# Self-attention on one core: the four units of query chunk 0 first, then chunks 3, 2 and 1

### What is the reference?

```
x = x + attn(layernorm(x))
# attn, with (B, T) = (1, 2048), H = 16, D = 16
att = einsum('bhqd,bhkd->bhqk', q, k) * D ** -0.5
att = where(causal, att, -inf)
att = softmax(att, axis=-1)
out = einsum('bhqk,bhkd->bhqd', att, v)
x = x + cross_attn(layernorm(x), ctx)
x = x + experts(layernorm(x))
```

### Which lines change?

One line gives the order of the 16 units, and all that follows from it (the woven order, the semaphore counts, the buffers' turns) is worked out from it. Before, (0, 0) came first and (1, 0), (2, 0), (3, 0) came last; after, all four units of chunk 0 come first and (3, 1) is last.

```diff
 def chunk_order():
 
-    return [(0, 0)] + [(g, qc) for qc in (3, 2, 1) for g in range(NG)] + [(1, 0), (2, 0), (3, 0)]
+    return [(g, qc) for qc in (0, 3, 2, 1) for g in range(NG)]
```

### What did one profiled run look like?

The page is one execution under the profiler, slowest core; times in us unless marked ns, Lnnn a source line. Parts: engine busy times, 40 slices in busy tenths (PEclk is TensorE's granted clock), DMA queues, the critical chain, the costliest instruction groups (busy, mean ns, idle before and its releaser), DMA issues. The chain is left out here.

```text
span 1216.8 us, 18378 instructions
## 1 busy us (share of the span) xinstructions
PE 1084.0 (89%) x6617; PEld 630.9 (52%) x6617; DVE 783.6 (64%) x1814; ACT 674.7 (55%) x828; POOL 261.3 (21%) x297
## 2 busy tenths in 40 slices
PE   6889999999999999864799999797549999999997
PEld 4654443444444344354699999695433344343443
DVE  5669898888888888259555565475953344344443
ACT  4641476667766677643233333223137888878884
POOL 0001010011111111344400000215503443444443
PEclk9876699999999999887799999896559999999998
DMA  3000000000000000041100000004455455546542
GB/s 106 1 9 1 1 1 1 2 2 2 2 1 2 1 3 2 2 137 57 46 0 0 0 0 0 11 1 114 99 128 124 105 115 126 125 104 147 113 105 69
DMA packets 24619, 56.71 MB, mean 47 GB/s; under 512 B 4990, under 2 KB 15870, under 8 KB 20350
## 3 DMA queue, kind: packets, MB, share of 16 engines
q1 hardware_dynamic: 24544, 55.74, 18.7%
HBM read 46.02 MB, written 3.15 MB: 40 GB/s over the span
## 5 line engine op out<-in xcount | busy, mean ns | idle before, releaser
L713 ACT ACTIVATE att_prob<-att_banks 128x1024 f32<-128x1024 f32 (+3 forms) x320 | 270.5, 897 | 166.7 <-PE att_banks L671 165.5
L1667 ACT ACTIVATE ffn_hid<-ffn_banks 128x1024 f32<-128x1024 f32 x256 | 243.0, 1028 | 52.0 <-PE ffn_banks L1620 52.0
L735 DVE TENSOR_REDUCE att_pmax<-att_banks 128x1 f32<-128x512 f32 x384 | 242.3, 683 | 26.8 <-PE att_banks L649 25.7
L649 PE MATMUL att_banks<-keep_kst,keep_qst 62*128 62x512 f32 (+3 forms) x640 | 219.3, 482 | 10.9 <-DVE att_pmax L739 3.6
L649 PEld LDWEIGHTS att_banks<-keep_kst,keep_qst 62*128 62x128 f32 x640 | 102.2, 198 | 178.6 <-DVE att_pmax L735 106.5
L1681 DVE SCALAR_TENSOR_TENSOR keep_v<-ffn_banks,keep_b,keep_attn 128x512 f32<-128x512 f32 x128 | 96.1, 751 | 147.6 <-PE ffn_banks L1628 128.1
L1611 POOL TENSOR_TENSOR keep_v<-keep_v 128x512 f32<-128x512 f32 x96 | 123.4, 1286 | 211.7 <-DVE keep_v L1681 207.1
L1620 PE MATMUL ffn_banks<-keep_stack,keep_w 98*128 98x512 f32 x512 | 154.1, 424 | 9.9 <-ACT ffn_hid L1667 6.7
L685 PE MATMUL att_banks<-att_prob,keep_vh 128*32 128x512 f32 (+3 forms) x1280 | 153.9, 555 | 0.1
L671 PE MATMUL att_banks<-keep_qst,keep_kst 64*128 64x512 f32 (+3 forms) x640 | 148.0, 404 | 5.5 <-ACT att_prob L713 5.4
L640 POOL TENSOR_SCALAR_AFFINE_SELECT att_prob<-att_prob 128x256 f32<-128x256 f32 x128 | 51.3, 406 | 459.1 <-ACT att_prob L713 457.8
(11 more groups left out here) (225 smaller groups left out, 1566.8 us busy)
## 6 DMA issues: line engine op xcount, KB each, us to landing
keep_attn<-scratch_gates SPq DMA_DIRECT2D x128, 256.0 KB, 4.7
keep_stack<-route_th SPq DMA_DIRECT2D x32, 128.0 KB, 2.4
keep_attn<-in_x SPq DMA_DIRECT2D x4, 512.0 KB, 7.7
keep_x<-in_x SPq DMA_DIRECT2D x4, 512.0 KB, 7.6
keep_stack<-route_tl SPq DMA_DIRECT2D x16, 128.0 KB, 2.3
out<-keep_x SPq DMA_DIRECT2D x4, 512.0 KB, 6.3
keep_wf<-in_ctx SPq DMA_DIRECT2D x1, 1664.0 KB, 7.2
keep_wf<-in_ctxT SPq DMA_DIRECT2D x1, 1602.0 KB, 9.9
```

What stands on the lines that cost most here:

```text
L649: return pe.matmul(banks[:, bank, 0:width], qst[rows, at(query(g, h, qb * P), P)], kst[rows, at(key(g, h, c * CH), width)], start=True, st ...
L713: act.activation(prob[:, k % plan.SLOTS, heads, off:CH], banks[:, 2 * pair:2 * pair + 2, off:CH], ACT.Exp, scale=SCALE).then_inc(exp_done, 1)
L735: return dve.tensor_reduce(out, banks[:, bank, 0:width], AX.X, ALU.max)
L1667: act.activation(hid[:, first:first + len(own), :], banks[:, A + UB * (j % AS):A + UB * (j % AS) + len(own), :], ACT.Gelu).then_inc(gelu_d ...
```

### How fast was the old version?

| | us |
|---|---|
| median of three runs | 1213.73 |
| the profiled execution | 1218.63 |
| its span | 1216.8 |
| self-attention in the span | about 77 to 525 |
| TensorE busy | 1084.0 (89%) |
| VectorE busy | 783.6 (64%) |
| ScalarE busy | 674.7 (55%) |
| GpSimd busy | 261.3 (21%) |

### What was expected?

Self-attention was taken as bound by TensorE in steady state. The terms summed to between 0.5 us faster and 4.5 us slower; against that stood an unsized gain of up to 10 us, and the forecast was 1212 us, between 1199 and 1226.

### Faster or slower?

The kernel needs nearly the same time, 0.38% more.

| | before | after |
|---|---|---|
| median of 19 runs, us | 1211.17 | 1216.57 |
| ratio after to before, 95% interval | | 1.0038, [1.0027, 1.0049] |
| the profiled execution, us | 1218.63 | 1217.58 |
| its span, us | 1216.8 | 1215.8 |
| attention, from its first matmul to its last copied output (L721), us | 446.4 | 448.3 |

The kernel became slower by 0.38%, that is by 3.3 to 5.9 us (the interval times 1211.17). The profiled execution of the kernel before was well above its median, so the two spans can't be subtracted; attention is compared by landmarks inside it.

A forecast was written before the change was run, and what follows sets the result against it.

The forecast's parts named there:

- 3 x 8.8 = 26 us of tail: End of attention: the three short chunk 0 units, about 8.8 us each, cost 26 us there before the change.
- The last chunk 1 unit without maxima beside it: New tail: with no maxima to fill its waits, this unit's some 18 us cost 3.5 us by the tail's idle share.
- 22 to 27 us of scoring: Front: three units' scoring takes 22 us of TensorE at about 7.5 us each, or 27 us at clock 0.84.
- The sum of these terms: Front against tail in attention: between 0.5 us faster and 4.5 us slower, before the unsized gain.
- the dearer front of the sum: Front: scoring of the three units at the clock of 0.84 seen there, 27 us.
- a gain I can't size: Front: scoring falling behind chunk 0 maxima would fill TensorE's slow stretch under VectorE's long one, up to 10 us.
- The way to a slower time: Mixed front stays at half clock, some 15 us more, 1228 us; chance of slower by over 0.5%: 0.26.
- 37 us of work: Front: the three short units' work, said to take some 15 us more if the clock stays at half.

### Why the prediction missed

The kernel became slower by 0.38% (1211.17 to 1216.57 us in the medians, 3.3 to 5.9 us by the interval of the ratio); the forecast was 1212 us, called about as fast as before and likelier faster than slower (three runs known by then had a median of 1213.73).

**The main cause.** Attention is bound by TensorE, and with the changed order of units TensorE does more of its work at the lower of its two clock levels (1.2 instead of 2.4 GHz, a granted clock of 0.50). The mean granted clock of the whole kernel was 0.920 before (39 executions) and 0.916 after (19), so that 102.4 instead of 97.3 us were not granted (one less the clock, times the span), 5.1 us more for a mean time 3.6 us longer, while the clock times the span stayed at 1112 to 1114 us. Three other orders of the same units lie on the same line. With the three short units just ahead of the last unit, only the end as after the change, 97.9 us were not granted and the kernel was as fast as before (ratio 0.9996, [0.9977, 1.0015]). With two of the three units in front 107.4 us were not granted and it was 0.64% slower; with the three behind the first chunk 3 unit it was 108.3 us and 0.61%.

Six traces of these five orders say the same of attention: 394 to 397 us of TensorE work at full clock, 20 to 23 us idle, and between 26 and 41 us lost to the clock, for attentions of 444.8 to 456.6 us. In front, three short units cost 30.4 us: 26.0 of work at full clock, 3.2 lost to the clock, with 0.84 and 0.70 over 97 to 117 us, and 1.2 idle. At the other end they had cost 27.0 us in the first trace (22.0 as a tail and 5.0 as maxima beside the last chunk 1 unit). With two of them in front, the clock there was 0.50, 0.61 and 0.83, and each cost 12.7 us instead of 10.1: 9.5 us more than before the change were lost to the clock. With the scoring of the front units cut to the first 128 queries of each block, the front took 89.7 us instead of 86.9: 10.3 us less work at full clock, and 12.8 us more lost, at a clock of 0.50 instead of 0.93 over 109 to 137 us.

The Trainium skill, page "TensorE: Matmul & The Clock Gate", section "Terms", puts the penalty of throttled time at that time times one minus the granted share, so at half clock at half the time. By that rule the traces agree in direction and roughly in size: from the slices' clocks, taken as a mix of the two levels, 88.9 us of attention were at half clock in the slowest order and 58.0 us in the fastest; half of the difference is 15.5 us, and attention differed by 11.8 us. Counted over TensorE's busy time alone, the loss differs by 14.9 us (41.0 less 26.1); the slowest order had also 1.7 us less work at full clock and 1.4 less idle, which no run explains.

**What the tail returns: nearly right in sum, wrong in its parts.** The prediction took 3 x 8.8 = 26 us of tail for three units, from one wait of 8.1 us. The tail was 22.0 us: two of its units took 8.6 and 8.8 us from copy to copy, the third 4.6, and the wait was that of the slowest. The last chunk 1 unit without maxima beside it was taken to cost 3.5 us more; it took 5.0 us less (14.05 us from copy to copy instead of 19.0). So by the landmarks of one trace the end returned 27.0 us where 26 - 3.5 = 22.5 were reckoned. Leaving the three units out of the kernel before altogether made it 23.8 us faster in the runs and attention 26.4 us shorter in the traces, so prices read from single traces are sure to some 3 us only.

**What the front costs: too little.** It was put at 22 to 27 us of scoring, with the maxima costing the same in either place, which leaves them out of both sums. The front grew by 30.4 us, 26.0 of them TensorE's work at full clock, scoring and maxima together.

**The step that failed.** The sum of these terms lay between 0.5 us faster and 4.5 us slower, and its slower end is close to the 4.6 us measured (0.38% of 1211.17). That is in part luck: the dearer front of the sum, 27 us, was 3.4 too low, its end of 22.5 us was 4.5 too low, and the two errors nearly cancel. The forecast left the sum for "a gain I can't size": scoring that falls behind the maxima of chunk 0 and fills TensorE's slow stretch, up to 10 us. It didn't come. The last short unit's output was copied at 134.2 us, and ScalarE then waited 29.3 us for the next scores, against 28.7 before the change; the stretch with maxima alone is as long and as slow (clock 0.50) as before. The kernel lays down one fixed order of instructions, so late scoring may hold up the maxima behind it rather than slip past them; no run tests that.

**The way to a slower time** that it named, a front that stays at half clock, is the one that happened, in part: not for the whole front and 15 us, but for parts of it, with 3.2 us lost there. It also reckoned with 37 us of work for the three units, where the front shows 26.0 us at full clock. The two orders in which more of it happened, two units in front and three behind the first chunk 3 unit, were slower by 0.64% and 0.61%.

**What stays open.** The traces show 1.4 to 1.9 us more in attention, the runs 3.3 to 5.9. Both traces of the kernel before hold an incident: a unit of 31.85 us instead of 30.4 at a clock of 0.91 and 0.92 in one, a last chunk 1 unit of 21.4 us instead of 19.0 in the other, and both executions had a mean clock of 0.915 where 39 executions average 0.920. Without the first incident, attention before would be near 444.9 us and the change would cost 3.4 us; that is reckoned, not measured, and no trace of a typical execution of the kernel before was taken. The time behind attention differs between executions by more than this (687 to 693 us in all the traces, and 693.2 and 688.0 us in two of the same kernel), so how much of the 5.1 us that were not granted lies in attention isn't shown. Why the clock takes the course that it takes for an order is open as well: issuing the first unit's 16 maxima matmuls twice didn't raise it earlier, and the front took 4.5 us longer, 4.4 of them lost to the clock.

### What carries over to other kernels?

Where TensorE binds, write down busy time times granted clock, slice by slice, for each variant: it tells lost clock from added work and from new waits. Where a trace may be untypical, compare the mean clock of all executions too. A reordering that moves small units to a place with a low clock pays for them at that clock, and it can move the clock of the units around it too, so price them there and not where they stand now. A gain that can't be sized from a row shouldn't move the forecast away from the sum that can.

### What did the runs show of the hardware?

- Less work took longer: with 6.8 us less of exponentials and with narrower scores and products, the front went from 86.9 to 89.7 us, while the mean clock over it went from 0.69 to 0.54.
- TensorE's matmul records can fill a stretch with the clock still at the lower level: 19.80 of 20 us at 0.50 where it ran maxima matmuls alone (137 to 157 us). Its weight loads waited for VectorE for 10.5 of these 20 us, and VectorE was busy for 19.80, so the records, whose ends are modelled, hide a pace that VectorE sets. The level rose to 1.00 where scores and products ran beside them (113 to 137 us).
- The course of the clock over attention was the same in two executions of the changed kernel, in every 4 us to 0.01, though one took 3.1 us longer as a whole. Two executions of the kernel before agreed in front to 0.02 and differed near 365 us (0.57 against 1.00) and from 493 to 517 us.
- 16 more matmuls in front cost 4.5 us, of which 4.4 were lost to the clock, and 48 on top of them 0.7 us, with a clock of 0.55 against 0.93 over 109 to 113 us.
